# Counting edge sources in 4 dense steps rather than 14, and 13 edge pairs rather than 24 between the dense steps

**Profile.** One profiled execution on the slowest core, in us unless ns is written; L12 is line 12 of the kernel. 1 busy time (PEld: TensorE's weight loads), 2 busy tenths in 40 slices (PEclk: granted clock), 3 DMA queues, 4 the chain that ended last, 5 costly groups with the idle time before them and its releaser, 6 DMA issues.

```text
span 1382.5 us, 16630 instructions
## 1 busy us (share of the span) xinstructions
PE 826.2 (60%) x3665; PEld 542.0 (39%) x3665; DVE 1078.3 (78%) x3835; ACT 799.7 (58%) x2074; POOL 1013.7 (73%) x1004
## 2 busy tenths in 40 slices
PE   1666620334444355345343999888888888888930
PEld 0223300122233233233132667555555565555620
DVE  8999999999999999999996666555555555555650
ACT  0133367778778778878877555544544545545540
POOL 6777517777777777777776777777777777777775
PEclk9887855556666666666666999999999999999975
DMA  5367679999988988988984333333333333333321
GB/s 219 115 237 252 232 254 388 361 363 364 346 313 304 340 311 313 337 321 295 341 288 176 97 100 102 102 107 105 108 109 108 108 112 110 110 112 109 93 94 65
DMA packets 85709, 287.58 MB, mean 208 GB/s; under 512 B 27599, under 2 KB 42642, under 8 KB 60777
## 3 DMA queue, kind: packets, MB, share of 16 engines
q1 hardware_dynamic: 30056, 116.45, 25.4%
q10 hardware_dynamic: 14368, 102.81, 18.3%
q0 software_dynamic: 41184, 67.26, 16.3%
HBM read 168.44 MB, written 128.85 MB: 215 GB/s over the span
## 4 chain that ended last, share of the span: by engine, by line
DVE 49%; POOL 30%; issue 10%; DMA 6%; PE 2%; ACT 2%; POOLq 0%; DVEq 0%; ACTq 0%
DVE bst L646 17%; DVE xy L623 15%; POOL out_dram L389 11%; POOL xs L360 10%; POOL xd L370 9%; DMA out_dram<-xd,rix 4%; DVE mv L639 4%; DVE oh_hi L607 3%; DVE oh_lo L605 3%; ACT xy L435 1%; DVE ab L685 1%; DVE xd L746 1%; DVE ab L686 1%; PE ps L831 1%; DVE split_h L558 1%
## 5 line engine op out<-in xcount | busy, mean ns | idle before, releaser
L435 ACT ACTIVATE xy<-xy,nmr,rstd 128x256 f32<-128x256 f32 (+1 forms) x783 | 404.4, 588 | 194.4 <-DVE nmr L631 194.4
L379 POOL DMA_INDIRECT look<-degree_root_table,tix x396 | 394.6, 996 | 160.4 <-issue 120.1
L831 PE MATMUL ps<-w_sb,ab 128*128 128x256 f32 x1584 | 415.6, 421 | 0.0
L792 PE MATMUL ps<-xs,match 128*1 128x256 f32 x394 | 128.8, 411 | 402.5 <-ACT xs L476 337.0
L831 PEld LDWEIGHTS ps<-w_sb,ab 128*128 128x128 f32 x1584 | 326.7, 212 | 76.3 <-issue 27.1
L646 DVE BATCH_NORM_STATS2 bst<-xy 128x6 f32<-128x256 f32 (+1 forms) x783 | 261.7, 402 | 0.0
L389 POOL DMA_INDIRECT out_dram<-xd,rix x198 | 199.8, 1009 | 65.9 <-issue 57.1
L360 POOL DMA_INDIRECT xs<-in_x_dram,rix x198 | 202.6, 1023 | 60.4 <-issue 58.9
L370 POOL DMA_INDIRECT xd<-in_x_dram,rix x198 | 200.7, 1014 | 60.3 <-issue 60.3
L623 DVE TENSOR_TENSOR xy<-xy,ps 128x2048 f32<-128x2048 f32 x98 | 219.4, 2239 | 0.3 <-DMA xy<-in_x_dram 0.3
L792 PEld LDWEIGHTS ps<-xs,match 128*1 128x1 f32 x394 | 20.7, 80 | 459.4 <-issue 459.4
(11 more groups left out here) (77 smaller groups left out, 944.7 us busy)
## 6 DMA issues: line engine op xcount, KB each, us to landing
xy<-in_x_dram SPq DMA_DIRECT2D x97, 1024.0 KB, 7.3
out_dram<-xy ACTq DMA_DIRECT2D x97, 1024.0 KB, 7.7
kr<-edge_keys SPq DMA_DIRECT2D x99, 128.0 KB
look<-degree_root_table,tix POOLq DMA_INDIRECT x396, 5.7
xs<-in_x_dram,rix POOLq DMA_INDIRECT x198, 2.9
xd<-in_x_dram,rix POOLq DMA_INDIRECT x198, 2.8
out_dram<-xd,rix POOLq DMA_INDIRECT x198, 2.9
xy<-in_x_dram SPq DMA_DIRECT2D x1, 672.0 KB, 7.8
```

Of the source, the lines that this page charges most:

```text
L379: nc.gpsimd.indirect_dma_start(look[:, t, k:k + 1], None, table, bass.IndirectOffsetOnAxis(ap=tix[:, t, k:k + 1], axis=0), bounds_check=la ...
L435: ins = nc.scalar.activation(xy[0:pc, slot, r, :], xy[0:pc, slot, r, :], ACT.Identity, scale=rstd[0:pc, slot, r:r + 1], bias=nmr[0:pc, slo ...
L792: nc.tensor.matmul(ps_c, match[:, t // 2 % NM, t % 2, 0:1], xs[:, t % KX, :], start=True, stop=True).then_inc(s_csum, 1)
L831: last = nc.tensor.matmul(acc, ab[:, q % NA, m, h, k, :], w_sb[:, m, k, :], start=False, stop=(h == 1 and m == 1 and k == KB - 1))
```

**Old kernel.**

| | before |
|---|---|
| time, median of 3 runs | 1384.76 us (1383.94 to 1384.98) |
| the profiled execution: its time, its span | 1384.35 us, 1382.5 us |
| busy DVE, POOL, PE, ACT | 1078.3, 1013.7, 826.2, 799.7 us |
| share of the span on the chain that ended last | DVE 49%, POOL 30%, issue 10%, DMA 6% |
| look-ups, busy on POOL | 394.6 us, 396 of 996 ns |
| scatters, source gathers, destination gathers | 198 each, 1009, 1023 and 1014 ns |

**Computes.**

```python
out_deg = jnp.maximum(jax.ops.segment_sum(ones, src, num_segments=n), 1.0)
in_cnt = jax.ops.segment_sum(ones, dst, num_segments=n)
t1 = feat @ W1
msg = t1[src] + feat[src] * feat[dst] @ W2
msg = msg / (jnp.sqrt(out_deg[src]) * jnp.sqrt(out_deg[dst]))[:, None]
agg = jax.ops.segment_sum(msg, dst, num_segments=n)
embed = jnp.where(in_cnt[:, None] > 0, t1 + agg, jnp.zeros_like(t1)) + b
embed = jax.nn.leaky_relu(embed, negative_slope=0.01)
embed = embed / jnp.maximum(jnp.linalg.norm(embed, axis=1, keepdims=True), 1e-12)
x = _layernorm(x + embed, axis=-1)
```

**Patch.** The 40 batches of counting go 10 to a dense step (they were 3), half of a step's batches before its statistics and half behind. `LS`, the dense step at which the histogram is complete, is 4 (it was 14). The first pair step stands behind dense step 19 (it was 24), there are 13 among the dense steps (24), one every 6 steps (3). In the scatter loop sources are gathered 26 pairs ahead (27); among the look-ups there is one pair of source gathers less, and they start at the thirteenth group of look-ups (the ninth).

```diff
     HB = 3
-    PER_STEP = 3
+    PER_STEP = 10
     LS = -(-BATCHES // PER_STEP)
...
-    EARLY = 24
-    XLEAD, DLEAD = 27, DP - 2
+    EARLY = 13
+    XLEAD, DLEAD = 26, DP - 2
...
-    FIRST_PAIR, EVERY = LS + 10, 3
+    FIRST_PAIR, EVERY = LS + 15, 6
...
                 look_up(g)
-                if g >= 8 and (g - 8) % 2 == 0 and more < XLEAD + 2:
+                if g >= 12 and g % 2 == 0 and more < XLEAD + 2:
                     gather_sources(more)
...
-                for k in counted[0:1]:
+                for k in counted[:len(counted) // 2]:
                     one_hots(k)
...
-                for k in counted[1:]:
+                for k in counted[len(counted) // 2:]:
                     one_hots(k)
```

**Estimate beforehand.** The prediction took GpSimd's queue of indirect transfers as the bound, with two dates to move, table and dense stores: 1384.8 us, less 38 for earlier scatters, plus 2.6 behind, about 1349 us, range 1337 to 1370.

**Effect.** Faster: a run takes 2.7% less time than it did.

| | before | after |
|---|---|---|
| time, median | 1384.53 us (1383.94 to 1384.98, 4 runs) | 1346.32 us (1344.73 to 1348.91, 4 runs) |
| ratio | 1 | 0.9726 (95%: 0.9708 to 0.9744) |
| span of the profiled execution | 1382.5 us | 1345.8 us |
| counting complete, read by VectorE (L613) | 185.9 us | 133.6 us |
| first and last look-up (L379) | 201.2, 743.9 us | 165.9, 705.7 us |

A forecast was written before the change was run, and what follows sets the result against it.

The forecast's parts named there:

- The table: Degree table ahead of the look-ups: about 55 us earlier, less 5 to 15 us, covering GpSimd's 40.0 us wait.
- The stores: Dense steps on VectorE: 11 pairs fewer at 4.13 us end them 45 us earlier, less 5 to 10 us.
- The stretch of scatters: GpSimd's queue behind the dense stores: one more pair of source gathers there makes it 2.6 us longer.
- The queue should hardly starve: Scatter stretch: four pairs ready instead of fifteen, but pairs come every 6.5 us and leave every 7.7 us.
- The way to slower: TensorE behind the dense steps: pair steps run at 7.5 us, not 6.5, and set the end, 1423 us; slower 0.04.
- The sum: Whole kernel: 1384.8 - 38 + 2.6, about 1349 us.

The follow-up runs named there:

- eighteen pairs: The changed kernel with 18 edge pairs among the dense steps, one every 4 (instead of 13, one every 6): 1366.18 us, 0.9868 of the kernel before.
- half the products: The changed kernel without the second weight's products in the edge pairs, 8 of TensorE's 33 instructions in a pair: 1344.89 us.

**Why the prediction was right.**

**The main cause.** GpSimd's queue of 990 indirect transfers is the kernel's length, and it stood still for 40.0 us while the degree table was made. The change makes the table early enough that this wait is gone, and takes enough off the dense steps that their last store is issued 38.7 us earlier too, so that the queue doesn't wait for the stores instead. The first scatter starts 39.0 us earlier (711.7 against 750.7 us) and the time falls by 38.2 us. In both kernels the last thing that the scatters waited for was these stores (5.9 us before, 4.9 us after). Both halves are needed, as the runs show: with the new counting alone the kernel took 1389.8 us (the 40 us wait for the table became one of 44.8 us for the dense stores), with the new pairs alone 1379.4 us (the table wait stayed at 40.8 us), with both 1346.3 us.

**The table, forecast to be early enough to save the whole 40.0 us.** This step was mis-sized in two terms. The forecast let the table come 55 us earlier less 5 to 15 us of VectorE waiting for TensorE's counting; the histogram was complete 52.3 us earlier, so only 2.5 us of the 54.8 (ten dense steps of 5.48) were lost. (The two starts by which the forecast told its 5.48 us, 670.09 and 675.61, are 5.52 us apart; the next step there takes 5.48, and nothing hangs on the difference.) But the first look-up starts 35.3 us earlier, not 40.0: the 100 gathers in front of it became slower, which the forecast did not have. In the stretch 27 to 166 us (line, operation, count, busy us and mean ns of one, idle us), first before, then after:

```profile
L370 POOL DMA_INDIRECT xd<-in_x_dram,rix x64 | 67.0, 1046 | 19.5 <-issue 19.5
L360 POOL DMA_INDIRECT xs<-in_x_dram,rix x36 | 36.8, 1023 | 11.0 <-issue 10.7 <-POOL xs L396 0.3
```

```profile
L370 POOL DMA_INDIRECT xd<-in_x_dram,rix x64 | 68.7, 1074 | 19.5 <-issue 19.5
L360 POOL DMA_INDIRECT xs<-in_x_dram,rix x36 | 39.4, 1095 | 11.0 <-issue 10.7 <-POOL xs L396 0.3
```

That is 4.3 us in all. It cost nothing here, since the look-ups still ended 4.9 us before the dense stores let the scatters start; that was not foreseen. The wait for the table had become 0 and the queue itself the limit of the look-ups, so the rest of the earliness of the table (52.3 less 35.3 us) buys nothing. The look-up stretch then gave back 2.9 us of this, near the 2.6 us forecast for the pair of source gathers that left it: the last look-up starts 38.2 us earlier.

**The stores, forecast 45 us earlier less 5 to 10 us.** Right. VectorE's last dense addition starts 38.7 us earlier (688.9 against 727.6 us). The forecast priced a pair at 4.13 us of VectorE: 11 pairs are 45.4, less the 2.0 us that VectorE waited for the counting, less 4.8 us more that it waited for loads (5.1 against 0.3 us). These add up to 38.6 us, and the two waits, for which 5 to 10 us were allowed, came to 6.8. The price of a pair is borne out by two runs. With the new pairs alone the last dense addition starts 47.0 us earlier than before, 4.27 us for each of 11 pairs. With five more pairs among the dense steps it starts 17.7 us later than in the changed kernel; it had 2.6 us less of these waits, so that a pair took 4.06 us, and the time rose by 19.9 us.

**The stretch of scatters, forecast 2.6 us longer.** Right: 634.1 against 631.8 us, 2.3 us.

**The queue should hardly starve.** Right. Beyond the 4.9 us for the dense stores it never waits longer than 0.3 us behind the look-ups, though only five pairs were ready at the first scatter (16 before; the forecast said four and fifteen). The way to slower, TensorE's step as the limit, is refuted by the run that left out half of the products: 8 of 33 TensorE instructions fewer in a pair, and 1344.9 us against 1346.3. TensorE stays ahead because a pair costs it 6.54 us (from the products of one pair to those of the next on the chain) and the queue 7.9 us (six transfers of 1.31 us). In the trace the margin is smallest for the sixth pair, normalised 21.2 us before its scatter (719.3 and 740.5 us), and over the next sixty pairs grows by some 1.4 us from one to the next. That TensorE is busy through 1000 to 1200 us is no sign of a limit: it works off pairs whose rows were gathered ahead.

**The sum.** Forecast -38 us for the first scatter and +2.6 us behind it, 1349 us; measured 39.0 us earlier and 2.3 us longer in the profiled executions, and 1346.3 us as the median.

The reading that carried this was that a queue with a transfer every 1.3 us and no other wait is the bound, though its engine is busy for only 73% of the span. Behind the first scatter the queue has no gap over 0.3 us, while the DMA engines' share in the windows from 775 to 1320 us is 0.32 to 0.40. The Trainium skill's page "Perfetto Trace Analysis", section "What "DMA-bound" means", counts an issuing engine whose track is solid with DMA slices as one of the ways to be DMA-bound, and says that the window shown there is the making of descriptors, not the movement of data. The trace agrees with it.

**What to carry to other kernels.**

- Look for the one serial queue before the busiest engine: VectorE had more busy time (1078 us against 1014 us), but with 0.3 us added to each transfer GpSimd was occupied for about 1311 of the 1382.5 us (990 transfers).
- When a queue has to keep two dates, move both: here one half of the change alone cost 5 us, the other saved 5, and both together saved 38.
- A chain of waits that jumps to another engine may name work that merely ended just then. Look up which buffer the waiting instruction needs and when it came free, and take work from that engine to see whether the end moves, before it is tuned.

**What the runs showed of the hardware.**

- GpSimd's gathers are issued more slowly while VectorE counts more densely. In the stretch 27 to 166 us a destination gather takes 1046 ns with 3 batches to a dense step (in the kernel before, and with the new pairs alone) and 1074 to 1075 ns with 10 batches (changed kernel, counting alone, eighteen pairs, half the products); a source gather 1023 and 1095 to 1096 ns. From 75 to 100 us VectorE starts 47 one-hot operations of L605 with 10 batches and 31 with 3. Once the counting is over (134 to 166 us) a destination gather takes 998 ns in the changed kernel, against 1028 ns in the kernel before, which still counts. It is not a heavier load on the DMA engines, whose share between 75 and 100 us fell from 0.76 to 0.23. The Trainium skill, "SBUF — State Buffer", section "SBUF: two separate sides", says that a VectorE operation in a two-port performance mode locks GpSimd out, so that it can't write descriptors meanwhile. The traces agree with it in direction, with 28 and 72 ns more to a gather; no run here shows which mode the one-hot operations run in, and the cause was not isolated.
- TensorE's counting products were shorter where they came more densely: 354 to 364 ns in the mean in the four kernels with 10 batches to a dense step, 425 ns in the kernel before and 397 ns with the new pairs alone. The granted clock from 50 to 125 us was 0.90 to 0.92 in these four against 0.80 and 0.86 (1.00 is 2.4 GHz, 0.50 is 1.2 GHz). The kernel before and the pairs alone differ by 28 ns with the same counting, so the density is not all of it. VectorE waited only 2.0 us for these products at the end of the counting in the changed kernel.
- An indirect transfer costs GpSimd nearly the same whether a row is 4 bytes (look-up, 996 ns) or 1 KB (scatter, 1006 ns), so the count of transfers, not their bytes, is the length of the queue.
